# Shift rows, context chunks, value products and expert splits placed otherwise in an eight-core attention, state-space and expert kernel

**Profiler page.** How to read it: one execution, slowest core, us unless ns; L and a number is a source line. 1 busy time by engine, 2 the same in 40 slices (tenths; PEclk the granted TensorE clock), 3 DMA queues, 4 the chain that set the end, 5 groups by cost and what they waited for, 6 DMA issues and landing times.

```text
span 120.3 us, 3310 instructions; the slowest of 8 cores (116.5 to 120.3 us)
## 1 busy us (share of the span) xinstructions
PE 99.5 (83%) x1273; PEld 71.9 (60%) x1273; DVE 76.3 (63%) x180; ACT 60.2 (50%) x122; POOL 58.6 (49%) x80
## 2 busy tenths in 40 slices
PE   6742979978889998799897999799889677589992
PEld 4302665324547655455475677689678456489991
DVE  6276267779996585498970483452340789984682
ACT  2310373348596859195965672075517224324360
POOL 1089209999940472818586000429359659900000
PEclk9975699999999999999999999999999999967999
DMA  3995034379048859563610000000210400000000
GB/s 55 178 286 206 0 140 167 112 126 378 12 154 266 161 214 279 180 195 157 216 41 0 0 5 0 0 5 0 65 57 0 116 0 0 3 5 0 0 0 22
DMA packets 4878, 11.44 MB, mean 95 GB/s; under 512 B 774, under 2 KB 2062, under 8 KB 4750
## 3 DMA queue, kind: packets, MB, share of 16 engines
q1 hardware_dynamic: 4384, 10.52, 28.3%
q10 hardware_dynamic: 480, 0.72, 2.9%
HBM read 8.71 MB, written 0.07 MB: 73 GB/s over the span
## 4 chain that ended last, share of the span: by engine, by line
PE 49%; DVE 26%; POOL 10%; issue 4%; ACT 4%; DMA 4%; ACTq 0%; SPq 0%; DVEq 0%; POOLq 0%
PE ps L613 9%; DVE half_max L955 8%; PE ps L591 5%; PE ps L750 5%; POOL k_stack L441 4%; PE ps L525 4%; DMA x<-in_x 4%; DVE xn L920 3%; PE ps L514 3%; PE ps L653 2%; POOL pow_out L375 2%; PE ps L578 2%; PE ps L736 2%; PE ps L742 2%; DVE pick L1128 2%
## 5 line engine op out<-in xcount | busy, mean ns | idle before, releaser
L955 DVE TENSOR_REDUCE half_max<-ps 128x1 f32<-128x401 f32 x64 | 33.9, 571 | 9.7 <-PE ps L525 8.9
L816 ACT ACTIVATE probs<-ps 128x1024 f32<-128x1024 f32 (+1 forms) x32 | 26.8, 866 | 6.8 <-PE ps L591 6.8
L613 PE MATMUL ps<-probs,values 128*32 128x192 f32 (+2 forms) x448 | 16.7, 270 | 0.7 <-issue 0.7
L525 PE MATMUL ps<-k_stack,q_m 64*128 64x401 bf16 x64 | 15.4, 336 | 1.8 <-DVE half_max L955 1.4
L613 PEld LDWEIGHTS ps<-probs,values 128*32 128x32 f32 (+1 forms) x448 | 11.3, 109 | 6.3 <-issue 4.4
L493 PE MATMUL ps<-spin 128*128 128x256 bf16 x91 | 13.1, 294 | 1.6 <-DVE spin L898 1.2
L375 POOL TENSOR_TENSOR pow_out<-pow_in,exponents 128x1 f32<-128x1 f32 x6 | 3.3, 551 | 21.1 <-DVE pow_in L914 21.1
L887 ACT ACTIVATE gate<-ps,bgu 114x128 f32<-114x128 f32 x24 | 8.2, 366 | 10.2 <-PE ps L742 10.2
L415 POOL TENSOR_TENSOR w_lo<-wgu,w_hi 128x684 bf16<-128x684 f32 x8 | 11.9, 1484 | 0.6
L591 PE MATMUL ps<-q_sc,k_stack 64*128 64x128 bf16 (+1 forms) x208 | 11.6, 220 | 0.4 <-ACT probs L816 0.3
L493 PEld LDWEIGHTS ps<-spin 128*128 128x128 bf16 x91 | 9.4, 107 | 3.5 <-DVE spin L898 1.2
(11 more groups left out here) (192 smaller groups left out, 182.5 us busy)
## 6 DMA issues: line engine op xcount, KB each, us to landing
wgu<-in_wgu SPq DMA_DIRECT2D x8, 342.0 KB, 6.4
w<-in_w SPq DMA_DIRECT2D x1, 1368.0 KB
ctx_in<-in_ctx SPq DMA_DIRECT2D x1, 800.5 KB, 8.8
k_stack<-k_hi SPq DMA_DIRECT2D x2, 400.2 KB, 4.1
cw<-in_cw SPq DMA_DIRECT2D x1, 768.0 KB, 9.7
k_stack<-k_hi SPq DMA_DIRECT2D x7, 100.1 KB, 2.0
ctx_in<-in_ctx ACTq DMA_DIRECT2D x3, 200.5 KB, 5.7
k_stack<-k_lo SPq DMA_DIRECT2D x4, 100.1 KB, 2.0
```

The source lines that it names most:

```text
L525: last = pe.matmul(o[:, 0:CH], q_m[rows_, b, g].rearrange("p r q -> p (r q)"), keys_stack(a)[rows_, chunk(c)], start=True, stop=True)
L613: last = pe.matmul(ps[32 * group:32 * group + 32, SUMS_BANK, cols], values[0:m, b, k, VW * g + at:VW * g + at + 32], probs[0:m, n % NPROB, ...
L816: nc.scalar.activation(probs[0:m, n % NPROB, 0:k, :].rearrange("p k (h c) -> p h k c", h=2), ps[0:m, bank:bank + 2, 0:P * k].rearrange("p ...
L955: dve.tensor_reduce(half_max[:, a % 2, p, c:c + 1], o[:, 0:CH], AX.X, ALU.max).then_inc(s_by_dve, 1)
```

**Old kernel.**

| what | us |
|---|---|
| median of three runs | 122.12 |
| profiled execution | 122.39 |
| its span, slowest core | 120.3 |
| busy: TensorE, VectorE, ScalarE, GpSimd | 99.5, 76.3, 60.2, 58.6 |
| 64 maxima of m (VectorE, line 955), mean of one | 33.9, 0.571 |
| 24 of the P sums in the chain | 0.69 |
| six 256-column sums over three row groups, all six records (line 543, at 71.50) | 0.64 |
| chain in the expert stage: `norm`, `gap`, `we` on VectorE | 1.39, 1.26, 1.38 |
| the same kind of small VectorE operation beside an idle GpSimd (`dist`, `wts`) | 0.14 to 0.23 |
| maxima of slots 0 to 7 known to GpSimd at | 25.59, 29.87, 34.48, 40.60, 47.38, 53.49, 58.41, 63.34 |
| end of the sums of the last slot | 72.2 |
| end of the last accumulation | 118.3 |
| granted TensorE clock of the eight cores | 0.956 to 0.985 |

**Task.**

```python
# x: (16, 64, 128), ctx_1024: (16, 1601, 128)
# 1. cross attention of x (normalised) over the context, 16 heads of 8
q, k, v = heads(query @ Wq.T + bq), heads(key @ Wk.T + bk), heads(value @ Wv.T + bv)
weights = softmax(einsum('bhqd,bhkd->bhqk', q, k) / sqrt(8))
x = x + einsum('bhqk,bhkd->bhqd', weights, v) (merged) @ Wo.T + bo
# 2. a Mamba-2 block over 64 tokens, then an MLP with gelu, each after a layer norm
x = x + mamba2(layernorm(x), ...)
x = x + mlp(layernorm(x), ...)
# 3. eight experts, the two of greatest distance to their centroid weighted by a softmax
w, sel = top_k(dist, 2); w = softmax(w); we = scatter(w, sel)
for e in range(8):
    h = silu(xs @ Wg[e] + bg[e]) * (xs @ W1[e] + b1[e])
    out = out + we[:, e:e+1] * (h @ W2[e] + b2[e])
```

**Change tried.**

- The ones in `k_stack` of slots 1 to 7 are copied by two DMAs (`shift_rows`) from the rows of slot 0, where GpSimd filled the whole tile by three memsets.
- The four context chunks of batch 0 are issued two each on two queues, and the order of the first K and of x changes.
- The value products become three bf16 products each, of high and low terms of the context and of Wv; ScalarE and GpSimd make those terms. For batch 1 they stand one per slot.
- Seven expert weights are held instead of three, `cw` lies in `k1_full`, and GpSimd splits experts 0 to 5 within and right behind the slots.
- The sums f of batch 0 move from slot 6 to slot 5 and are ordered by kind; the rounds of the last two slots are ordered anew.

```diff
-    order = [("D", 15, 0), ("K", 0, 0), ("K", 0, 1), ("x", 0, 0), ("K", 0, 2), ("K", 0, 3), ("q", 0, 0), ("q", 0, 1)]
-    order += [("v", 0, 0), ("v", 0, 1), ("D", 4, 0)] + m(2) + [("v", 0, 2)] + m(1) + [("v", 0, 3)] + m(1)
-    order += [("K", 1, 0)] + m(2) + [("K", 1, 1)] + m(2) + [("K", 1, 2)] + m(2) + [("K", 1, 3)] + m(1)
+    order = [("D", 14, 0), ("K", 0, 0), ("K", 0, 1), ("K", 0, 2), ("x", 0, 0), ("K", 0, 3), ("q", 0, 0), ("q", 0, 1)]
+    order += [("v", 0, 0), ("v", 0, 1), ("v", 0, 2), ("v", 0, 3), ("D", 2, 0)] + m(2)
+    order += [("K", 1, 0)] + m(2) + [("K", 1, 1)] + m(2) + [("K", 1, 2)] + m(2) + [("K", 1, 3)] + m(3)
...
-    extra = {2: [("v", 1, 0), ("v", 1, 1)], 3: [("v", 1, 2), ("v", 1, 3)], 6: [None, None, None, ("f", 0, 0)],
-             7: [None, ("i", 1, 0)]}
-    for s in range(1, SLOTS):
+    extra = {2: [("v", 1, 0)], 3: [("v", 1, 1)], 4: [("v", 1, 2), None, ("v", 1, 3)], 5: [None, None, None, ("f", 0, 0)]}
+    for s in range(1, SLOTS - 2):
...
+    s, last = SLOTS - 2, SLOTS - 1
+    order += [("S", s, 0)] + m(2) + [("P", s - 1, 2), ("P", s - 1, 3), ("S", s, 1)] + m(1) + [("P", s, 0)]
+    order += [("S", s, 2), ("P", s, 1), ("S", s, 3), ("P", s, 2), ("t", last, 0), ("P", s, 3)]
+    order += [("S", last, 0), ("S", last, 1), ("i", 1, 0), ("P", last, 0), ("S", last, 2), ("P", last, 1)]
+    order += [("S", last, 3), ("P", last, 2), ("f", 1, 1), ("P", last, 3)]
...
-        NSTAGE = 3
+        NSTAGE = 7
...
-        cw = sb("cw", [P, TAPS, CONV])
+        cw = k1_full[:, 0:TAPS * CONV].rearrange("p (k c) -> p k c", k=TAPS)
...
# SyncE
+            def shift_rows(slots):
+                to = k_stack[TERMS:P:STEP].rearrange("p b g k -> p (b g) k")[:, slots, :]
+                sp.dma_start(to, k_stack[TERMS:P:STEP, 0, 0, :].unsqueeze(1).to_broadcast(to.shape)).then_inc(s_ones, 16)
...
             sp.wait_ge(s_ones0, 1)
+            shift_rows(slice(1, G))
             sp.wait_ge(s_khi, NCH)
             stack(sp, 0, 0)
...
+            shift_rows(slice(G, SLOTS))
...
# GpSimd
             power(1, slice(0, 1))
-            pool.memset(k_stack[:, 0, 1, :], 1.0).then_inc(s_ones, 1)
-            pool.memset(k_stack[:, 0, 2:G, :], 1.0).then_inc(s_ones, 1)
+            def low_ctx(c):
+                pool.wait_ge(s_cthi, c + 1)
+                ks = new_chunk(c)
+                pool.tensor_tensor(ctx_lo[:, ks], ctx_in[:, 0, ks], ctx_hi[:, ks], ALU.subtract).then_inc(s_ctlo, 1)
+
+            for c in range(NCH - 1):
+                low_ctx(c)
+            pool.wait_ge(s_wvq, 16)
+            pool.tensor_tensor(wv_hi[:], wv, times_one([P, P]), ALU.mult).then_inc(s_wsplit, 1)
+            pool.wait_ge(s_wsplit, 1)
+            pool.tensor_tensor(wv_lo[:], wv, wv_hi[:], ALU.subtract).then_inc(s_wsplit, 1)
+            pool.wait_ge(s_ctx0[3], 16)
+            ks = new_chunk(3)
+            pool.tensor_tensor(ctx_hi[:, ks], ctx_in[:, 0, ks], times_one([P, ks.stop - ks.start]),
+                               ALU.mult).then_inc(s_cthi, 1)
+            low_ctx(3)
...
+            emptied(pool, ("q", 0, 1))
+            masked_queries(pool, 1, slice(0, G)).then_inc(s_qm_b1, 1)
+            split_keys(0)
+            split_keys(1)
+            shift(0)
+            split_keys(2)
+            split_keys(3)
+            shift(1)
+            split_ctx(0)
+            split_ctx(1)
+            shift(2)
+            split_ctx(2)
+            split_ctx(3)
+            shift(3)
+            split_expert(0)
...
+            shift(4)
+            split_expert(1)
+            expert_hi(2)
+            shift(5)
+            expert_lo(2)
+            split_expert(3)
+            shift(6)
+            split_expert(4)
...
+            shift(7)
+            taps(0, 1, 2, 3)
...
-            pool.memset(k_stack[:, 1], 1.0).then_inc(s_ones, 1)
-            shift(0)
-            split_keys(0)
...
             scaled_by_channel()
+            split_expert(5)
             pool.memset(euler[:], float(np.exp(1.0))).then_inc(m_dec, 1)
...
-            split_expert(3)
+            split_expert(6)
             power(4, slice(3, 4))
...
-            split_expert(4)
+            split_expert(7)
             power(6, slice(5, 6))
-            split_expert(5)
             pool.wait_ge(m_top, 1)
             pool.tensor_tensor(pow_out[:, 6:8], top[:, 0:2], exponents[:, 6:8], ALU.pow).then_inc(s_powers, 1)
-            split_expert(6)
-            split_expert(7)
...
# TensorE
+            def product3(out, lhs_hi, lhs_lo, rhs_hi, rhs_lo):
+                pe.matmul(out, lhs_hi, rhs_hi, start=True, stop=False)
+                pe.matmul(out, lhs_hi, rhs_lo, start=False, stop=False)
+                return pe.matmul(out, lhs_lo, rhs_hi, start=False, stop=True)
...
-                        last = pe.matmul(o[0:n, at:at + P], ctx_in[:, a, ks], wv, start=True, stop=True)
+                        pe.wait_ge(s_wsplit, 2)
+                        pe.wait_ge(s_ctlo, NCH * a + min(NCH, (ks.stop - 1) // CH + 1))
+                        last = product3(o[0:n, at:at + P], ctx_hi[:, ks], ctx_lo[:, ks], wv_hi[:], wv_lo[:])
...
-                    for g in groups:
-                        rows_ = slice(32 * g, 32 * g + 32)
-                        if kind == "f":
-                            last = pe.matmul(o[rows_, 0:256], sel[:, 0:32], osum[:, a, g, :], start=True, stop=True)
-                        if a == 0 or kind == "i":
-                            pe.matmul(o[rows_, 256:448], sel[:, 64:96], osum[:, a, g, 0:192], start=True, stop=True)
-                            last = pe.matmul(o[rows_, 448:512], sel[:, 96:128], osum[:, a, g, 192:256],
+                    def summed(cols, by, of):
+                        for g in groups:
+                            done = pe.matmul(o[32 * g:32 * g + 32, cols], sel[:, by], osum[:, a, g, of],
                                              start=True, stop=True)
+                        return done
+
+                    if kind == "f":
+                        last = summed(slice(0, 256), slice(0, 32), slice(0, 256))
+                    if a == 0 or kind == "i":
+                        summed(slice(256, 448), slice(64, 96), slice(0, 192))
+                        last = summed(slice(448, 512), slice(96, 128), slice(192, 256))
...
# ScalarE
-            for c in range(3):
+            for c in (0, 2):
                 act.dma_start(ctx_in[:, 0, new_chunk(c)], A["ctx"][:, 0, new_chunk(c)]).then_inc(s_ctx0[c], 16)
+            act.dma_start(early[:], A["early"]).then_inc(s_early, 16)
...
+            def ctx_high(c):
+                act.wait_ge(s_ctx0[c], 16)
+                nc.scalar.copy(ctx_hi[:, new_chunk(c)], ctx_in[:, 0, new_chunk(c)]).then_inc(s_cthi, 1)
...
+                    if what[1] == 0 and what[2] < NCH - 1:
+                        ctx_high(what[2])
                     keys(*what[1:])
```

More of the change, by code:

```diff
@@ L92, in script @@
         order += [("S", s, 2)] + more[1] + m(2) + [("P", s, 0)]
[L93 to L96, removed]
+        order += [("t", s + 1, 0), ("S", s, 3)] + more[2] + m(2) + [("P", s, 1)] + more[3]
+    s, last = SLOTS - 2, SLOTS - 1
[3 more added lines that the diff above has]
+    order += [("S", last, 3), ("P", last, 2), ("f", 1, 1), ("P", last, 3)]
+    assert taken[0] == len(units)
+    order += [("e", 1, 0), ("f", 1, 0), ("h", 1, 0), ("D", 4, 0), ("w", 0, 0)]
     return order
@@ L152, in program @@
         nident_bf = sb("nident_bf", [P, P], BF16)
+        wv_hi = sb("wv_hi", [P, P], BF16)
+        wv_lo = sb("wv_lo", [P, P], BF16)
         spin = sb("spin", [P, 256], BF16)
@@ L177, in program @@
         ctx_in = sb("ctx_in", [P, BC, LK])
+        ctx_hi = sb("ctx_hi", [P, LK], BF16)
+        ctx_lo = sb("ctx_lo", [P, LK], BF16)
         k1_full = sb("k1_full", [P, LK])
@@ L249, in program @@
         s_stack = [sem(f"s_stack{s}") for s in range(SLOTS)]
-        (s_init, s_pconst, s_ln, s_xn, s_qlow, s_khi, s_qm0, s_qm, s_qm_b1, s_rowmax,
+        (s_init, s_pconst, s_wsplit, s_cthi, s_ctlo, s_ln, s_xn, s_qlow, s_khi, s_qm0, s_qm, s_qm_b1, s_rowmax,
          s_shift, s_filled, s_by_act, s_by_dve, s_score, s_exp, s_pv, s_osum, s_rden, s_bv, s_xres) = [
-            sem("s_" + n) for n in "init pconst ln xn qlow khi qm0 qm qm_b1 rowmax shift filled "
+            sem("s_" + n) for n in "init pconst wsplit cthi ctlo ln xn qlow khi qm0 qm qm_b1 rowmax shift filled "
             "by_act by_dve score exp pv osum rden bv xres".split()]
@@ L318, in _, with chunk0 @@
         def _(sp):
[L319 to L324, removed]
+            def chunk0(c):
+                sp.dma_start(ctx_in[:, 0, new_chunk(c)], A["ctx"][:, 0, new_chunk(c)]).then_inc(s_ctx0[c], 16)
+            def shift_rows(slots):
+                to = k_stack[TERMS:P:STEP].rearrange("p b g k -> p (b g) k")[:, slots, :]
+                sp.dma_start(to, k_stack[TERMS:P:STEP, 0, 0, :].unsqueeze(1).to_broadcast(to.shape)).then_inc(s_ones, 16)
             def load_expert(e):
@@ L329, in load_expert @@
```

(64 more changed lines are left out.)

**Outcome.** Faster: a run takes 3.7% less time than it did.

The changed kernel took 117.71 us (median of 10 runs, 116.64 to 120.07) against 122.14 us before (median of 10). The ratio is 0.963, 95% interval 0.958 to 0.968: 4.4 us faster. The forecast was 108.6 us with a range of 105.5 to 113.5, so the direction held, and the time lies 4.2 us above the range.

The account below looks back on a forecast made before the run. Four stages were taken to have different limits, GpSimd's memsets and splits and TensorE's value products among them: 122.1 - 4.0 (start) - 2.0 (slots) - 1.5 (last slots) - 6.0 (experts) = 108.6 us, range 105.5 to 113.5.

Parts of the forecast that it names:

- Experts: Routing and expert stage: five VectorE operations beside GpSimd's splits, 7.35 us, would take about 1.2; -6.0 counted, TensorE then limiting.
- Slots: Slots 2 to 4: four value products, 1.10 us on TensorE, become 0.65 in bf16, one per slot partly covered; -2.0.
- the cost of moved splits: Strongest way to end slower: GpSimd's splits delay shifts, 1 us in each of 8 slots, about 123 us; slower 0.03.
- Start: Before the first maxima: `xn` without memsets about 0.4 us instead of 4.13, and the third memset's exposed 1 us gone; -4.0.
- Last slots: ScalarE's 2.42 us wait for batch 0's sums f goes, against about 1.3 us of TensorE in slot 5; net -1.5.

**Why the prediction was right in direction and 9 us too low.**

**What decided the outcome.** The kernel is 4.4 us faster because GpSimd no longer splits expert weights while VectorE does the routing: from `t_tok` to the last accumulation 21.44 us became 16.25. With the splits and loads of the experts put back alone, that stage took 21.54 us again and the kernel 120.73 us; with that part alone in the kernel before it took 118.80. It is not more, first, because the same part changes which loads are in the DMA queues in slots 3 and 4, and TensorE's next instructions come late: it stands for 1.9 to 3.3 us on every core of the profiled execution, and its clock is then halved for some 6 us. The fourth to the sixth slot maximum took 16.06 us instead of 12.30. With the loads spread out over the kernel and nothing else changed, it took 11.61, and the kernel 114.18 us.

**How much of the miss that is.** The forecast was 108.6 us, 9.1 below the measured time. Spreading the loads gives back 3.0 to 3.5 us of that, and 114.18 is still above the range. In stage medians the rest comes from terms that were too large: 2.0 at the start, 1.9 in the last slots, about 1 in the slots even where nothing disturbs them, and 0.8 in the experts.

**Experts: -6.0 forecast, -5.2 measured.** The reading was that five small VectorE operations wait for a split on GpSimd, and that TensorE limits the stage once they don't. It held: the five (`t_tok`, the second `norm`, `gap`, the two `pick`, `we`) take 1.29 us together where they took 7.35. The granted clock stays full there now. Why the stage gained 0.8 us less than forecast was not looked into. The Trainium skill, page "SBUF — State Buffer", section "SBUF: two separate sides", says that the two engines share a pair of ports which one of them holds for its whole instruction, if the VectorE instruction runs in a 2-port mode or has two SBUF inputs beside a GpSimd instruction that reads SBUF. The trace agrees: `gap`, with two inputs, takes 1.26 us beside a split and 0.16 without one.

**Slots: -2.0 forecast, and the step that failed.** The step was that four value products cost 1.10 us, that three bf16 passes should cost 0.65, and that one group per slot lets VectorE cover part of it, with nothing else changed in the slots. From the second to the sixth maximum the kernel lost 5.3 us instead. What the step put at nothing is the instruction stream and the loads beside it. The forecast looked at GpSimd for the cost of moved splits, and not at the loads, which had to move with them. A sign was in the trace before: one wait of 0.72 us labelled issue (for nothing that the profile shows) in slot 4, on a core whose DMA engines were busy to about three quarters. I passed over it as a detail.

The term itself was also twice too large. The twelve bf16 products of a group take about 0.7 us, as forecast (12.61 to 13.4 us on one core, 0.06 us apart). But with the value products of batch 1 put back to f32 in their new places, the stages from the second to the fourth and to the sixth maximum took 10.8 and 12.2 us where nothing disturbed them, as before (10.7 and 12.3): one group per slot gained nothing. With bf16 they took 10.5 and 11.6, so the products gain 0.9 us in all.

The Trainium skill, page "Runtime: NRT & Kernel Launch", section "Instruction fetch mechanics", states that engines fetch instructions by DMA in blocks of 16 KiB (256 instructions), mostly hidden. The trace agrees on the block, with packets of 16 KB about every 240 recorded instructions; on "hidden" the measurement decides otherwise, with stands of up to 3.3 us after the change.

**Start: -4.0 forecast, -2.0 measured.** The reading was that `xn`, and the chain later, wait for GpSimd's memsets of `k_stack`. Those waits went: `xn` takes 0.96 us instead of 4.13 (0.4 was forecast, but it now ends with a term subtraction on GpSimd), and the 5.38 us memset is gone from the chain. The term was too large because the first maximum does not follow `xn`. The new order puts all 13 value tiles ahead of the first maxima, and on core 0 they end at 16.6 us with waits of 0.55 and 0.72 us for VectorE in between. The first maximum starts at 15 to 19 us in the runs, typically about 1 us earlier than before (17.4 against 18.4, medians). Another 0.6 us come within the eight maxima of the first slot, which no longer have value products among them, and 0.5 between the first and the second slot. Only this last part can be the shift that no longer waits for the memset; that was not separated.

**Between the second and fourth maximum**, +1.5 us that the forecast did not have. On five of eight cores the clock fell to half somewhere between 24 and 34 us. It did so at this place on 18 of 32 cores in four variants of the changed kernel, the two with spread loads among them, so the weight loads are not its cause; in the kernel before, without and with the expert part of the change, it did on 1 of 16. So it belongs to the new start, order or value products. Just ahead of it the first product t, which subtracts the shift, waits 0.88 to 0.90 us on every core of the changed kernel, where it waited at most 0.56 before. That this wait lowers the clock was not tested, and some cores kept their clock behind it.

**Last slots: -1.5 forecast, +0.4 measured.** ScalarE's wait for the sums of batch 0 was expected to go, with the sums moved a slot earlier, at 1.3 us of TensorE in slot 5. The sums ordered by kind are cheaper, but ScalarE still waits for them in their new place, and the last slot has longer waits. On one core, ScalarE's timeline:

```profile
62.85 0.58 ACT L873 COPY num<-ps 128x512 f32<-128x512 f32 x1 [1.75 <-PE ps L604]
...
67.81 0.27 ACT L875 CAST q_sc<-ps 128x128 bf16<-128x128 f32 x1 [0.73 <-PE ps L595]
...
68.66 1.94 ACT L886 ACTIVATE probs<-ps 128x1024 f32<-128x1024 f32 x2 [0.20 <-PE ps L656]
...
73.17 0.37 ACT L900 COPY osum<-ps 128x256 f32<-128x256 f32 x1 [1.08 <-PE ps L678]
```

The wait is 1.75 us (it was 2.42), and the sixth to the eighth maximum takes 1.1 us longer. In the last slot the copy of the queries waits 0.73 us for the product t, where it had no wait before, and the last copy of a sum 1.08 us (0.68). From the eighth maximum to the last sum only 0.7 us are gained. The two nearly cancel. The 1.1 us do not come from the splits: with the splits and loads of the experts put back, the sixth to the eighth maximum still took 10.96 us, and with the expert part alone it took 9.85 on the one core whose stand lay outside it, as before. That leaves the moved sums and the new order of rounds, which were not separated; 0.9 of it lies between the seventh and the eighth maximum (5.79 us for 4.93).

**What to carry to other kernels.**

When work is moved earlier, its loads move earlier too, and the kernel's own instructions can come late beside them, as here. Look in the trace for waits labelled issue, compare the starts of the instruction packets with the instruction count between them, and hold loads back by semaphores that the compute reaches anyway, so that the DMA engines have pauses. Then look for the engine that now waits for a load held back too long. Read all cores: a stand on one of eight sets the time, and a fix that cures six of them can measure worse.

**What the runs showed of the hardware beyond expectation.**

- TensorE's instructions came in 16 KB packets on a DMA queue of their own, about every 240 matmuls and weight loads. With 2.5 MB of other traffic in 10 us a packet came 335 to 407 instructions after the one before it, and TensorE stood for up to 3.3 us (3.9 us in one experiment). The amount does not decide alone: the kernel before moved 2.4 MB in the same 10 us, with late packets and waits of at most 0.72 us. Why a packet on its own queue waits behind another queue's was not tested.
- TensorE went on 2.2 to 2.7 us after an instruction packet had started, at 28 of 29 such waits of 0.45 us or more in five kernels.
- A stand cost nearly twice its length: the fourth to the sixth maximum lost 4.45 us against the kernel with spread loads, with a median stand of 2.55 us; the remaining 1.9 us go with the half clock behind it (0.50 granted for about 6 us).
- A short stand (0.45 to 1.04 us, expert part alone) lowered the clock on one of eight cores only.
- Median cores can improve while the time worsens: with loads held back in the slots only, the cores' median of the last accumulation was 109.8 us, 3.3 us earlier than with the change as made, and the kernel took 119.49 us for 117.71.
